# The first two attention blocks of an adaptive-norm layer, written out by hand in a new order

## The chip, the cores and the metric

The kernel runs on one core of one Trainium2 chip. The metric is the device time of one execution in microseconds (us), lower is better. The engines of a core are TensorE (PE in the rows; PEld is its weight load), VectorE (DVE), ScalarE (ACT), GpSimd (POOL) and SyncE (SP), which issues all DMAs here. Each has its own instruction queue, works it off in order, and meets the others at semaphores.

## What is computed

Two sequences of 4096 tokens, 512 channels. A layer normalisation, modulated by vectors derived from a conditioning input, feeds a linear recurrence ("attention"); its gated result is added to the input, and a second modulated normalisation feeds a feed-forward network.

```python
mod = (silu(c) @ wmod).reshape(2, 6, 1, -1)          # sa, ca, ga, sb, cb, gb
h = layernorm(x) * (1 + ca) + sa
xx = prev(h) - h                                     # prev: one token earlier
lin = lambda mix, W: (h + xx * mix) @ W.T
r, alpha, g = sigmoid(lin(x_r, W_r)), sigmoid(lin(x_a, W_a)), sigmoid(lin(x_g, W_g))
decay = exp(-softplus(lin(x_w, W_w))); k = tanh(lin(x_k, W_k)); v = lin(x_v, W_v)
state = state * decay + alpha * k * v                # scan over tokens
m = groupnorm(r * state) * gn_w + gn_b               # 16 groups of 32 channels
x = x + ga * (m * g @ W_out.T + b_out)
h = layernorm(x) * (1 + cb) + sb
x = x + gb * (relu(h @ W1 + b1) @ W2 + b2)
```

## The kernel before

The 8192 tokens are worked off in 16 blocks of 512, first all of attention, then all of the feed-forward part. Channels lie on partitions, so the 512 channels are 4 chunks of 128.

**Pieces.** A block of attention has six projections, in the order w, k, a, v, r, g (`PROJ`). Each needs its own mixture of the token and its predecessor, made chunk by chunk: 6 x 4 = 24 pieces. Below, (i, n) is piece n of block i: n = 0 to 3 is w, 4 to 7 k, 8 to 11 a, 12 to 15 v, 16 to 19 r, 20 to 23 g. For a piece ScalarE scales the previous token (`scale_prev`), VectorE adds the current one (`mix_piece`), ScalarE rounds the sum to the matmul's type (`hi_piece`) and VectorE forms what rounding left off (`lo_piece`). Weights are split in the same way, w_hi by ScalarE (`split_hi`), the residue w_lo by VectorE (`split_lo` for a whole weight, `quarter_lo` for a quarter). TensorE then runs three matmuls, hi x hi, hi x lo, lo x hi (lines 67 to 69), for each of four outputs: 12 matmuls a piece. Between r and g of a block stands the output projection of the block before it, 48 matmuls (`output`).

**Rings.** `hi` and `lo` have four slots (`HI_RING`), so a piece can be made ready only when TensorE has done with the piece four earlier. Of the mixed pieces three lie in memory (`F32_RING`). The projections go round six PSUM banks (`PROJ_BANKS`): output o of projection m may start when what was six outputs earlier has been taken out of its bank. Of a, k, w, r and g ScalarE does this with the activation function (`out_of_psum`), of v VectorE by the product itself (`use_v`).

**Order.** Nothing plans at run time. Each engine's order is written out by hand: `first_body` for block 0, a loop over `body` from block 1, `last_body` for block 15. VectorE's share of a block is: mixing and residues of 24 pieces, `use_a` and `use_v` (u = k a v), `scan`, `use_r`, the transpose `turn`, the group norm (`group_sum`, `group_center`, `group_variance`, `group_scale`, `turn_back`), `gate_y` and `y_lo_chunk` for the output projection, and statistics and transposes of the rows of the next block. GpSimd computes the reciprocal roots between `group_variance` and `group_scale`.

**Later modulation.** The modulation needed late (attention gate, scale, shift and gate of the second half) is summed alongside the blocks: 16 parts, each loaded by SyncE (`load_part`) and reduced by VectorE in two instructions (`sum_part`) that need the SiLU of the conditioning rows (`sig_rows` on ScalarE, `silu_of_rows` on VectorE). One part falls in each of blocks 1 to 12, two in blocks 13 and 14; `TURN` is the first block with two. `take_later` copies the finished shift and scale; `attention_gate` makes the gate.

## Time and profile before

| | |
|---|---|
| time, median of 3 runs | 2655.58 us (2654.64 to 2655.89) |
| the profiled execution: its own time / its span | 2655.53 / 2653.7 us |
| PE busy | 2631.0 us (99%), 11544 matmuls |
| VectorE busy | 1800.1 us (68%), 2859 instructions |
| ScalarE busy | 1119.0 us (42%) |
| GpSimd busy | 738.8 us (28%) |

The span is the time between the first and the last instruction of the profiled execution. A busy share of 99% says only that TensorE nearly always has a matmul under way; matmuls overlap, so a recorded matmul of 0.39 us may start 0.23 us after the one before it. In the rows of the timeline the first number is the start in us from the span's start, the second the duration; a bracket at the end is the idle time of the engine just before, and what ended it. `ps` is PSUM. In the program the residues of pieces carry the name of the tile they share with the weights, w_lo, and their `hi` the name w_hi; the line tells them apart (1071 is `lo_piece`, 1086 `quarter_lo`, 152 `split_lo`; 681 is `hi_piece`, 146 `split_hi`).

### The profile page before, as it was taken

To read this page: it belongs to the slowest core of one execution; us is meant where nothing else is said; L and a number is where in the kernel's file an instruction comes from. 1 tells how busy PE (TensorE), PEld (TensorE's weight loads), DVE (VectorE), ACT (ScalarE), POOL (GpSimd) and SP (SyncE) were. 2 spreads that over 40 slices of the span, in tenths; PEclk is the share of its full clock that TensorE was granted. 3 is DMA by queue.
4 is the path that set the end of the run, shared out by engine and by line. 5 is a ranking of instruction groups with operands and counts; after the bars stand their busy time and mean duration, and the time that the engine had idled before them with its cause. 6 is when DMAs were issued, how large, how long until landed. Compare 5 with 4: busy or idle time off the path is not lost.

```text
span 2653.7 us, 35458 instructions
## 1 busy us (share of the span) xinstructions
PE 2631.0 (99%) x11544; PEld 2162.2 (81%) x11544; DVE 1800.1 (68%) x2859; ACT 1119.0 (42%) x1823; POOL 738.8 (28%) x676
## 2 busy tenths in 40 slices
PE   8899999999999999999999999999999999999999
PEld 5688888888888888888888888888888888888887
DVE  6999899988999989989754445453544454445542
ACT  7667767776677777766311111111111111111111
POOL 1332113333321233321522222222222222223222
PEclk9999999999999999999999999999999999999999
DMA  5112111111111112134311121202120211122110
GB/s 197 28 48 51 51 32 43 48 39 47 47 51 51 32 40 53 39 103 127 91 49 48 31 63 47 63 16 63 48 62 16 63 54 56 18 61 61 50 32 16
DMA packets 321570, 141.87 MB, mean 53 GB/s; under 512 B 268800, under 2 KB 268928, under 8 KB 321536
## 3 DMA queue, kind: packets, MB, share of 16 engines
q1 hardware_dynamic: 321536, 141.46, 19.6%
q8 instruction: 17, 0.28, 0.0%
q14 instruction: 17, 0.14, 0.0%
HBM read 75.34 MB, written 33.57 MB: 41 GB/s over the span
## 4 chain that ended last, share of the span: by engine, by line
PE 95%; DVE 3%; issue 1%; ACT 1%; DMA 0%; SPq 0%; DVEq 0%; POOLq 0%; POOL 0%; ACTq 0%
PE ps L67 32%; PE ps L69 32%; PE ps L68 31%; DVE mixed_in L1066 1%; PE ps L601 1%; DVE w_lo L1071 0%; DMA wmod_y<-in_wmod 0%; DVE x2t L1105 0%; DVE w_lo L1086 0%; PE ps L567 0%; ACT w_hi L681 0%; DVE square_normed L1157 0%; DVE xn L1856 0%; DVE gates L1119 0%; DVE g_sum L1147 0%
## 5 line engine op out<-in xcount | busy, mean ns | idle before, releaser
L1904 POOL TENSOR_TENSOR hid_lo<-hid,hid_hi 128x512 fp32r<-128x512 f32 x256 | 379.4, 1482 | 975.1 <-DVE hid_hi L1827 975.0
L1750 ACT ACTIVATE hid<-ps,b 128x512 f32<-128x512 f32 x256 | 176.2, 688 | 1037.6 <-PE ps L69 1037.6
L67 PE MATMUL ps<-w_hi 128*128 128x512 f32 x1520 | 593.5, 390 | 9.3 <-DVE w_lo L1071 2.9
L69 PE MATMUL ps<-w_hi,w_lo 128*128 128x512 f32 x1520 | 592.1, 390 | 0.0
L68 PE MATMUL ps<-w_lo,w_hi 128*128 128x512 f32 x1520 | 592.0, 389 | 0.0
L1827 DVE CAST hid_hi<-hid 128x512 fp32r<-128x512 f32 x256 | 111.2, 434 | 707.1 <-PE ps L69 609.8
L67 PE MATMUL ps<-w_hi,hid_hi 128*128 128x512 f32 x1024 | 398.7, 389 | 0.7 <-POOL hid_lo L1904 0.6
L68 PE MATMUL ps<-w_lo,hid_hi 128*128 128x512 f32 x1024 | 398.4, 389 | 0.0
L69 PE MATMUL ps<-w_hi,hid_lo 128*128 128x512 f32 x1024 | 398.3, 389 | 0.0
L67 PE MATMUL ps<-h_hi,w_hi 128*128 128x512 f32 x1024 | 398.3, 389 | 0.0
L68 PE MATMUL ps<-h_lo,w_hi 128*128 128x512 f32 x1024 | 398.3, 389 | 0.0
L69 PE MATMUL ps<-h_hi,w_lo 128*128 128x512 f32 x1024 | 398.3, 389 | 0.0
L681 ACT ACTIVATE w_hi<-mixed_in 128x512 fp32r<-128x512 f32 x380 | 240.1, 632 | 274.5 <-PE ps L69 255.6
L67 PEld LDWEIGHTS ps<-w_hi 128*128 128x128 f32 x1520 | 285.6, 188 | 73.7 <-DVE w_lo L1071 3.3
L69 PEld LDWEIGHTS ps<-w_hi,w_lo 128*128 128x128 f32 x1520 | 285.6, 188 | 59.7
L68 PEld LDWEIGHTS ps<-w_lo,w_hi 128*128 128x128 f32 x1520 | 285.8, 188 | 58.8 <-issue 0.2
L1071 DVE TENSOR_TENSOR w_lo<-mixed_in,w_hi 128x512 fp32r<-128x512 f32 x380 | 262.0, 690 | 72.2 <-ACT w_hi L681 71.6
L1066 DVE SCALAR_TENSOR_TENSOR mixed_in<-hT,unmix,mixed_in 128x512 f32<-128x512 f32 x380 | 279.8, 736 | 0.1
L673 ACT ACTIVATE mixed_in<-hT,mix 128x512 f32<-128x512 f32 x380 | 271.8, 715 | 2.3 <-DVE w_lo L1071 2.3
L1498 POOL TENSOR_TENSOR g_var<-g_sum,share 128x16 f32<-128x16 f32 x64 | 33.6, 524 | 803.7 <-DVE g_sum L1147 803.7
L67 PEld LDWEIGHTS ps<-w_hi,hid_hi 128*128 128x128 f32 x1024 | 192.0, 187 | 41.6 <-POOL hid_lo L1904 1.3
L68 PEld LDWEIGHTS ps<-w_lo,hid_hi 128*128 128x128 f32 x1024 | 192.4, 188 | 40.0
(135 smaller groups left out, 3400.5 us busy)
## 6 DMA issues: line engine op xcount, KB each, us to landing
x2t<-in_x SPq DMA_DIRECT2D x31, 1024.0 KB, 5.1
o<-o_stage SPq DMA_DIRECT2D x64, 256.0 KB, 2.0
x2t<-turned SPq DMA_DIRECT2D x240, 64.0 KB, 2.3
xn<-o SPq DMA_DIRECT2D x15, 1024.0 KB, 6.2
xn<-hT SPq DMA_DIRECT2D x240, 64.0 KB, 2.3
out<-x2t SPq DMA_DIRECT2D x15, 1024.0 KB, 8.1
w_raw<-in_W SPq DMA_DIRECT2D x8, 1024.0 KB, 5.4
part_tile<-in_wmod_t SPq DMA_DIRECT2D x16, 256.0 KB, 2.6
```

The source lines that it names most:

```text
L67: pe.matmul(acc, a_hi, b_hi, start=first, stop=False)
L68: pe.matmul(acc, a_hi, b_lo, start=False, stop=False)
L69: return pe.matmul(acc, a_lo, b_hi, start=False, stop=last)
L601: last = pe.matmul(proj_bank(o), w_raw[:, 0, k, o * P:(o + 1) * P], piece_tile(0, k), start=k == 0, stop=k == KC - 1)
L673: act.activation(piece_tile(b, n), hT[:, c, 0:TOK], ACT.Copy, scale=mix[:, n:n + 1]).then_inc(prev_scaled, 1)
L681: act.activation(in_hi[:, n % HI_RING], mixed_in[:, n % F32_RING], ACT.Copy)\
L1066: dve.scalar_tensor_tensor(made, hT[:, c, 1:1 + TOK], unmix[:, n:n + 1], made, ALU.mult, ALU.add).then_inc(mix_ready, 1)
L1071: dve.tensor_tensor(in_lo[:, n % HI_RING], mixed_in[:, n % F32_RING], in_hi[:, n % HI_RING].bitcast(F32), ALU.subtract)\
L1498: pool.tensor_tensor(g_var[:, c, :], g_sum[:, c, :], share[:], ALU.mult)\
L1750: act.activation(hid[:, j % 2], up_bank[j % 2], ACT.Relu, bias=b1[:, j:j + 1])\
L1827: dve.tensor_copy(hid_hi[:, j % 2], hid[:, j % 2]).then_inc(hid_hi_set, 1)
L1904: pool.tensor_tensor(hid_lo[:, j % 2], hid[:, j % 2], hid_hi[:, j % 2].bitcast(F32), ALU.subtract).then_inc(hid_lo_set, 1)
```

## The change

Block 0 gets another order on ScalarE and VectorE; block 1, so far the first turn of the loop, is written out as `second_body`, and the loop starts at block 2. The second half of a loop body moves unchanged into a function of its own, `body_end`. Partial sums of the later modulation start in block 2, so the part numbers and `TURN` (13 before, 12 now) shift: one part in each of blocks 2 to 11, two in each of 12, 13 and 14. `take_later` runs after the loop instead of at `TURN`. The residue of g's weight is formed in quarters. TensorE's order is the same; it waits for all quarters of a weight in every projection behind v.

```diff
-    TURN = 1 + LATER.index("gate") * KC
+    TURN = LATER.index("gate") * KC
     def part_of(i):
-        return (i - 1,)
+        return (i - 2,)
     def parts_of(i):
-        return 2 * i - 1 - TURN, 2 * i - TURN
+        return 2 * i - TURN - 2, 2 * i - TURN - 1
...
-        with sp.Fori(1, TURN) as i:
+        body(1, ())
+        with sp.Fori(2, TURN) as i:
             body(i, part_of(i))
...
-                pe.wait_ge(w_ready[m], KC if m == V_AT + 1 else 1)
+                pe.wait_ge(w_ready[m], KC if m > V_AT else 1)
```

ScalarE in `first_body`:

```diff
             out_of_psum(i, 2, (2, 3))
+            pieces(i, 16, 18)
+            split_hi(0)
+            pieces(i, 18, 20)
             split_hi(NP)
-            split_hi(0)
+            pieces(i, 20, 22)
             sig_rows()
-            pieces(i, 16, 20)
-            pieces(i, 20, 23)
+            pieces(i, 22, 23)
...
-            out_of_psum(i, 5, range(KC))
-            group_square(i, 0)
-            group_square(i, 1)
+            out_of_psum(i, 5, (0, 1))
             hi_piece(i + 1, 2)
             scale_prev(i + 1, 4)
+            out_of_psum(i, 5, (2, 3))
             hi_piece(i + 1, 3)
             scale_prev(i + 1, 5)
-            group_square(i, 2)
```

ScalarE in `second_body`, up to v (i = 1, j = 0):

```diff
+            group_square(j, 0)
+            group_square(j, 1)
+            pieces(i, 4, 5)
+            out_of_psum(i, 0, (0, 1))
+            group_square(j, 2)
+            pieces(i, 5, 6)
+            out_of_psum(i, 0, (2, 3))
+            group_square(j, 3)
+            pieces(i, 6, 9)
+            out_of_psum(i, 1, (0, 1))
+            pieces(i, 9, 10)
+            out_of_psum(i, 1, (2, 3))
+            pieces(i, 10, 11)
+            group_affine(j, 0)
+            pieces(i, 11, 12)
+            group_affine(j, 1)
+            pieces(i, 12, 13)
+            out_of_psum(i, 2, (0, 1))
+            group_affine(j, 2)
+            pieces(i, 13, 14)
...
```

VectorE in `first_body`:

```diff
-            split_lo(5)
-            for c in range(KC):
-                if c == KC - 1:
-                    use_v(i, 0)
+            for c in range(2):
                 use_a(i, c)
-                if c == KC - 1:
-                    use_v(i, 1)
-                piece(i, 16 + c, lambda: quarter_lo(NP, c) if c < KC - 1 else None)
-            quarter_lo(NP, KC - 1)
+                piece(i, 16 + c)
+            for q in range(KC - 1):
+                quarter_lo(5, q)
+            use_v(i, 0)
+            use_a(i, 2)
+            use_v(i, 1)
+            piece(i, 18)
+            use_a(i, 3)
             use_v(i, 2)
             use_v(i, 3)
+            piece(i, 19)
+            quarter_lo(5, KC - 1)
             for c in range(KC):
-                piece(i, 20 + c, lambda: quarter_lo(0, c))
                 scan(i, c)
+                piece(i, 20 + c)
             keep_state(i)
+            for q in range(KC):
+                quarter_lo(0, q)
+            mix_piece(1, 0)
             for c in range(KC):
                 use_r(i, c)
                 turn(i, c, EXCHANGE)
-                if c == 1:
-                    mix_piece(1, 0)
-                elif c > 1:
-                    piece(1, c - 2)
+                piece(1, c)
                 if c > 0:
                     group_sum(i, c - 1)
```

The centring and the variances of block 0's group norm, and the SiLU, stood here; they go into VectorE's `second_body`:

```diff
+        def second_body():
+            i, j = 1, 0
+            group_center(j, 0)
+            group_sum(j, 3)
+            group_center(j, 1)
+            dve.wait_ge(x_in, 16 * (i + 2))
+            piece(i, 4, lambda: group_variance(j, 0))
+            group_center(j, 2)
+            piece(i, 5, lambda: group_variance(j, 1))
+            group_center(j, 3)
+            piece(i, 6, lambda: layer_norm_stats(i + 1, 0))
+            group_variance(j, 2)
+            piece(i, 7, lambda: layer_norm_stats(i + 1, 1))
+            group_variance(j, 3)
+            piece(i, 8, lambda: layer_norm_stats(i + 1, 2))
+            layer_norm_stats(i + 1, 3)
+            for c in range(KC):
+                piece(i, 9 + c, lambda: group_scale(j, c))
+                turn_back(j, c)
+            for c in range(KC - 1):
+                piece(i, 13 + c, lambda: gate_y(j, c))
+                if c > 0:
+                    turn_rows(i + 1, c - 1)
+                quarter_lo(NP, c)
+            use_a(i, 0)
+            piece(i, 16, lambda: turn_rows(i + 1, 2))
+            turn_rows(i + 1, 3)
+            quarter_lo(NP, 3)
+            use_a(i, 1)
+            use_v(i, 0)
+            use_v(i, 1)
+            piece(i, 17, lambda: gate_y(j, KC - 1))
...
+            silu_of_rows()
+            for n in range(20, PIECES):
+                piece(i, n)
+            scan(i, 0)
+            scan(i, 1)
+            body_end(i)
...
-        take_later()
         attention_gate()
         with dve.Fori(TURN, blocks - 1) as i:
             body(i, parts_of(i))
+        take_later()
```

From v on both engines follow the loop's order again, through `body_end`.

VectorE in block 0, from the last transposed row tile of block 1 (`turned<-x2t`) to the product with v that frees its first bank (`x2t<-x2t,ps`). `x2t<-x2t,gates` is `use_a`, `w_lo<-w_raw,w_hi` the residue of a weight. Before, the first two of three like groups that stand ahead of the product with v:

```order
L1058 STREAM_TRANSPOSE turned<-x2t 128x4x4x32
L152 TENSOR_TENSOR w_lo<-w_raw,w_hi 128x2048
L1091 TENSOR_TENSOR x2t<-x2t,gates 128x512
L1066 SCALAR_TENSOR_TENSOR mixed_in<-hT,unmix,mixed_in 128x512
L1086 TENSOR_TENSOR w_lo<-w_raw,w_hi 128x512
L1071 TENSOR_TENSOR w_lo<-mixed_in,w_hi 128x512
L1091 TENSOR_TENSOR x2t<-x2t,gates 128x512
```

And the same stretch of the changed kernel, whole:

```order
L1096 STREAM_TRANSPOSE turned<-x2t 128x4x4x32
L1129 TENSOR_TENSOR x2t<-x2t,gates 128x512
L1104 SCALAR_TENSOR_TENSOR mixed_in<-hT,unmix,mixed_in 128x512
L1109 TENSOR_TENSOR w_lo<-mixed_in,w_hi 128x512
L1129 TENSOR_TENSOR x2t<-x2t,gates 128x512
L1104 SCALAR_TENSOR_TENSOR mixed_in<-hT,unmix,mixed_in 128x512
L1109 TENSOR_TENSOR w_lo<-mixed_in,w_hi 128x512
L1124 TENSOR_TENSOR w_lo<-w_raw,w_hi 128x512 x3
L1135 TENSOR_TENSOR x2t<-x2t,ps 128x512
```

Before, a group of use, mixing, W_out quarter and residue comes three times and the whole residue of g's weight stands ahead of it; now two groups without a quarter and three quarters of g's residue stand there.

ScalarE at the same place, from the two copies of a out of PSUM (`gates<-ps`). `w_hi<-w_raw` is the split of a weight, `rows_sb<-o_stage` is `sig_rows`. Before:

```order
L716 ACTIVATE gates<-ps 128x512 x2
L146 ACTIVATE w_hi<-w_raw 128x2048 x2
L733 ACTIVATE rows_sb<-o_stage 128x1024
L681 ACTIVATE w_hi<-mixed_in 128x512
L673 ACTIVATE mixed_in<-hT,mix 128x512
```

In the changed kernel:

```order
L717 ACTIVATE gates<-ps 128x512 x2
L682 ACTIVATE w_hi<-mixed_in 128x512
L674 ACTIVATE mixed_in<-hT,mix 128x512
L682 ACTIVATE w_hi<-mixed_in 128x512
L674 ACTIVATE mixed_in<-hT,mix 128x512
L146 ACTIVATE w_hi<-w_raw 128x2048
L682 ACTIVATE w_hi<-mixed_in 128x512
```

Both splits and the sigmoid stood ahead of piece (0,16); the splits now stand behind (0,17) and (0,19), the sigmoid behind (0,21).

VectorE in block 1 of the changed kernel, from the third quarter of W_out's residue to the products with v (`g_sig<-square_normed,g_sig` is `gate_y`):

```order
L1124 TENSOR_TENSOR w_lo<-w_raw,w_hi 128x512
L1129 TENSOR_TENSOR x2t<-x2t,gates 128x512
L1104 SCALAR_TENSOR_TENSOR mixed_in<-hT,unmix,mixed_in 128x512
L1096 STREAM_TRANSPOSE turned<-x2t 128x4x4x32
L1109 TENSOR_TENSOR w_lo<-mixed_in,w_hi 128x512
L1096 STREAM_TRANSPOSE turned<-x2t 128x4x4x32
L1124 TENSOR_TENSOR w_lo<-w_raw,w_hi 128x512
L1129 TENSOR_TENSOR x2t<-x2t,gates 128x512
L1135 TENSOR_TENSOR x2t<-x2t,ps 128x512 x2
L1104 SCALAR_TENSOR_TENSOR mixed_in<-hT,unmix,mixed_in 128x512
L1201 TENSOR_TENSOR g_sig<-square_normed,g_sig 128x512
L1109 TENSOR_TENSOR w_lo<-mixed_in,w_hi 128x512
```

In the loop body before, the same place (register and ISA rows form the values to wait for):

```order
L1058 STREAM_TRANSPOSE turned<-x2t 128x4x4x32
L1090 ISA
L1091 TENSOR_TENSOR x2t<-x2t,gates 128x512
L1065 REGISTER_ALU
L1066 SCALAR_TENSOR_TENSOR mixed_in<-hT,unmix,mixed_in 128x512
L1071 TENSOR_TENSOR w_lo<-mixed_in,w_hi 128x512
L1168 TENSOR_TENSOR y_lo<-g_sig,y_hi 128x512
```

No weight residue stood there before, all rows were transposed and all four `gate_y` done ahead of piece 16; now two transposes, one quarter and one `gate_y` fall behind it.

## Rows read from the trace of the kernel before

**Rows 1.** Busy time by stretch: us, each engine's busy time (instructions), PE clock, DMA, GB/s.
```profile
60.00:80.00 20.00, 17.45 (x71) 13.96 (x70) 18.99 (x29) 12.01 (x17) 0.00 (x0) 0.91 0.35 53
...
100.00:120.00 20.00, 17.04 (x74) 13.79 (x75) 19.83 (x32) 14.39 (x25) 19.41 (x17) 1.00 0.00 1
```
**Rows 2.** Timeline of TensorE: start, duration, instruction, idle before and its end.
```profile
66.28 0.39 PE L67 MATMUL ps<-w_hi 128*128 128x512 f32 x1
...
70.35 0.79 PE L67 MATMUL ps<-w_hi 128*128 128x512 f32 x1 [2.55 <-DVE x2t L1097]
...
73.47 0.39 PE L68 MATMUL ps<-w_lo,w_hi 128*128 128x512 f32 x1
...
92.97 0.49 PE L67 MATMUL ps<-w_hi 128*128 128x512 f32 x1 [0.52 <-DVE w_lo L1071]
...
101.50 0.50 PE L67 MATMUL ps<-w_hi 128*128 128x512 f32 x1 [2.41 <-DVE w_lo L1071]
...
110.05 0.50 PE L67 MATMUL ps<-w_hi 128*128 128x512 f32 x1 [1.46 <-ACT decay L716]
...
122.75 0.50 PE L67 MATMUL ps<-w_hi 128*128 128x512 f32 x1 [1.52 <-ACT x2t L716]
...
154.22 0.39 PE L67 MATMUL ps<-w_hi,y_hi 128*128 128x512 f32 x1
```
**Rows 3.** Busy time by stretch, from `turn_rows(1, 3)` to `group_center(1, 1)`.
```profile
58.94:169.29 110.35, 101.82 (x437) 82.11 (x436) 106.02 (x165) 75.28 (x124) 23.41 (x25) 0.98 0.18 39
```
**Rows 4.** Timeline of VectorE, its waits from 58.94 to 169.29, first and last.
```profile
64.07 0.69 DVE L1071 TENSOR_TENSOR w_lo<-mixed_in,w_hi 128x512 fp32r<-128x512 f32 x1 [1.01 <-ACT w_hi L681]
...
168.68 0.69 DVE L1071 TENSOR_TENSOR w_lo<-mixed_in,w_hi 128x512 fp32r<-128x512 f32 x1 [0.32 <-ACT w_hi L681]
```
**Rows 5.** Timeline of VectorE, one row for each class of instruction.
```profile
58.94 2.25 DVE L152 TENSOR_TENSOR w_lo<-w_raw,w_hi 128x2048 fp32r<-128x2048 f32 x1
61.11 0.68 DVE L1091 TENSOR_TENSOR x2t<-x2t,gates 128x512 f32<-128x512 f32 x1
61.71 0.75 DVE L1066 SCALAR_TENSOR_TENSOR mixed_in<-hT,unmix,mixed_in 128x512 f32<-128x512 f32 x1
...
86.26 0.68 DVE L1119 TENSOR_TENSOR gates<-x2t,gates 128x512 f32<-128x512 f32 x1
86.98 0.71 DVE L1126 STREAM_TRANSPOSE turned<-gates 128x512 f32<-128x512 f32 x1
...
100.76 0.69 DVE L1071 TENSOR_TENSOR w_lo<-mixed_in,w_hi 128x512 fp32r<-128x512 f32 x1
...
103.82 1.22 DVE L1001 TENSOR_TENSOR rows_sb<-rows_sb,o_stage 128x1024 f32<-128x1024 f32 x1
...
119.46 0.68 DVE L996 SCALAR_TENSOR_TENSOR gates<-part_tile,rows_sb 128x512 f32<-128x512 f32 x1
...
148.77 1.28 DVE L1105 TENSOR_TENSOR_SCAN x2t<-decay,state,x2t 128x512 f32<-128x512 f32 x1
```
**Rows 6.** Timeline of ScalarE: k out of PSUM; square, hi and scaling in block 1.
```profile
122.13 1.06 ACT L716 ACTIVATE x2t<-ps 128x512 f32<-128x512 f32 x2
...
169.65 1.14 ACT L765 ACTIVATE square_normed<-turned 128x512 f32<-128x512 f32 x2
170.74 0.64 ACT L681 ACTIVATE w_hi<-mixed_in 128x512 fp32r<-128x512 f32 x1
171.28 0.71 ACT L673 ACTIVATE mixed_in<-hT,mix 128x512 f32<-128x512 f32 x1
```
**Rows 7.** Timeline of GpSimd, the last reciprocal root of block 0.
```profile
113.82 3.28 POOL L1504 TENSOR_TENSOR g_rstd<-g_var,half 128x16 f32<-128x16 f32 x1
```
**Rows 8.** Timeline: VectorE in blocks 2 and 13, TensorE in block 13.
```profile
190.44 0.70 DVE L1071 TENSOR_TENSOR w_lo<-mixed_in,w_hi 128x512 fp32r<-128x512 f32 x1 [1.35 <-ACT w_hi L681]
...
1017.95 0.24 DVE L1011 TENSOR_SCALAR modulation<-later 128x8 f32<-128x8 f32 x2
...
1038.43 0.50 PE L67 MATMUL ps<-w_hi 128*128 128x512 f32 x1 [0.78 <-ACT x2t L716]
```

More of the change, by code:

```diff
@@ L818, in first_body @@
             scale_prev(i + 1, 3)
-            out_of_psum(i, 5, range(KC))
-            group_square(i, 0)
-            group_square(i, 1)
+            out_of_psum(i, 5, (0, 1))
             hi_piece(i + 1, 2)
             scale_prev(i + 1, 4)
+            out_of_psum(i, 5, (2, 3))
             hi_piece(i + 1, 3)
             scale_prev(i + 1, 5)
-            group_square(i, 2)
+        def second_body():
[20 more added lines that the diff above has]
+            pieces(i, 13, 14)
+            out_of_psum(i, 2, (2, 3))
+            group_affine(j, 3)
+            layer_norm(i + 1, 0)
+            pieces(i, 14, 15)
+            layer_norm(i + 1, 1)
+            layer_norm(i + 1, 2)
+            pieces(i, 15, 16)
+            layer_norm(i + 1, 3)
+            body_end(i)
         def body(i, parts):
@@ L893, in scalar @@
         first_body()
-        with act.Fori(1, TURN) as i:
+        second_body()
+        with act.Fori(2, TURN) as i:
             body(i, part_of(i))
@@ L1084, in quarter_lo @@
             if q == 0:
-                dve.wait_ge(w_hi_set, m if m > 0 else NP + 1)
+                dve.wait_ge(w_hi_set, NP + 1 if m == NP else m if m > 0 else NP)
             dve.tensor_tensor(w_lo[:, m, q], w_raw[:, m, q], w_hi[:, m, q].bitcast(F32), ALU.subtract)\
@@ L1201, in first_body, with second_body @@
                 turn(i, c, EXCHANGE)
-                if c == 1:
-                    mix_piece(1, 0)
-                elif c > 1:
-                    piece(1, c - 2)
+                piece(1, c)
                 if c > 0:
                     group_sum(i, c - 1)
-            group_center(i, 0)
-            group_sum(i, 3)
-            group_center(i, 1)
-            group_variance(i, 0)
-            group_center(i, 2)
-            group_variance(i, 1)
-            piece(1, 2)
-            group_center(i, 3)
-            piece(1, 3)
-            group_variance(i, 2)
-            silu_of_rows()
+        def second_body():
+            i, j = 1, 0
+            group_center(j, 0)
[28 more added lines that the diff above has]
+            piece(i, 17, lambda: gate_y(j, KC - 1))
+            use_a(i, 2)
+            piece(i, 18, lambda: y_lo_chunk(j, 0))
+            use_a(i, 3)
+            piece(i, 19, lambda: y_lo_chunk(j, 1))
+            y_lo_chunk(j, 2)
+            y_lo_chunk(j, 3)
+            use_v(i, 2)
+            use_v(i, 3)
+            silu_of_rows()
+            for n in range(20, PIECES):
+                piece(i, n)
+            scan(i, 0)
+            scan(i, 1)
+            body_end(i)
         def body(i, parts):
@@ L1313, in vector @@
         first_body()
-        with dve.Fori(1, TURN) as i:
+        second_body()
+        with dve.Fori(2, TURN) as i:
             body(i, part_of(i))
-        take_later()
         attention_gate()
```

7 lines of the change are left out of this document (6 added, 1 removed).

## The prediction, made before the changed kernel ran

> **What bounds the kernel now.** I read the table of busy time by stretch first. TensorE has work in every slice, and between 140 us and the end almost nothing interrupts it; in the stretches from 60 to 140 us it is idle while VectorE is busy for 19 to 20 us of every 20 [rows 1]. So the only place where this change can act is the end of attention block 0 and block 1. TensorE's own rows there give the size. A matmul starts 0.2267 us after the one before it while nothing is missing. From the first matmul of piece (0,16) at 66.28 to the first of block 0's output projection at 154.22 it has 28 pieces of 12, 336 matmuls or 76.2 us; it takes 87.9. The loss is 11.8 us: waits of 2.55, 0.52, 2.41, 1.46 and 1.52, a slow restart of some 0.27 at each, one more short stop, and, behind the first wait, matmuls 0.43 us apart until 73.47. The last is a stretch at the lower of TensorE's two clocks (1.2 instead of 2.4 GHz; the granted clock of the stretch is 0.91) and costs 1.4 us, seven matmuls in 3.12 us instead of 1.6 [rows 1, 2].
>
> Who is late is named in the same rows: the product with v that frees a bank, two residues of pieces, and two ScalarE copies out of PSUM. All five hang on VectorE's queue, whose row for 58.94 to 169.29 us shows 106.0 us busy of 110.35 [rows 3]. Both ends can be found in the two kernels: at 58.94 VectorE has turned the last row tile of block 1 (the code ahead of it is the same), and 169.29 is the start of `group_center(1, 1)`. In between it waits for ScalarE six times, 3.7 us together, the first time for 1.01 us at 64.07, because ScalarE was splitting two weights and taking a sigmoid [rows 4].
>
> **The change, part by part.** An instruction of VectorE starts about 0.08 us before the recorded end of its predecessor, so a product or residue of 512 columns costs 0.60, the mixing 0.66, the scan 1.20, the modulation's SiLU 1.14, a use of r 0.72 (the transpose behind it waits for it), a transpose 0.63, one partial sum 0.60, the residue of a whole weight 2.17 [rows 5].
>
> What VectorE no longer does in this stretch: two partial sums of the later modulation, 1.2 us, which go to block 12. What it does more: g's weight residue is four instructions instead of one, 4 x 0.60 - 2.17 = 0.23. All else (W_out's residue from block 0 into block 1, w's from pieces 20 to 23 to behind `keep_state`, the SiLU from the end of block 0 to behind (1,19), the group sums) stays inside the stretch; it changes only who waits. So VectorE's work falls by 1.0 us only, to 105.0, and the rest must come from its waits and from the order.
>
> Block 0. ScalarE takes piece (0,16) ahead of the weight splits, so the wait of 1.01 goes. Counted from 58.94, `use_v(0, 0)` has ahead of it two uses of a, two pieces and three quarter residues, 5.5 us: it starts at about 64.5, where v's first bank is just complete, and the second at 65.8. TensorE needs them at 67.6 and 68.3. The wait of 2.55 goes, and with it the slow clock that followed: 4.2 us. Further pieces are ready 2 to 4 us early, block 1 starts at 66.28 + 8 x 2.72 = 88.0 (its first residue starts at 85.6), and W_w's residue ends at 83.0. The waits of 0.52 and 2.41 go as well.
>
> Block 1. Up to the residue of (1,4) VectorE has from 58.94: 23 plain instructions and 12 residues of pieces, 35 x 0.60 = 21.0 (21.1 with rounding); 13 mixings, 8.5; 4 scans, 4.8; 4 uses of r with their transposes, 5.4; `keep_state`, 0.1. That is 39.9 with its short waits, so 98.85. A residue reaches TensorE 0.74 after its start [rows 2, 5]; TensorE wants the piece at 98.92 and gets it at 99.6: a wait of 0.7. From there to the residue of (1,16): 12 residues, 20 other plain ones, 12 mixings, 7 transposes, 31.3 us, and two waits of about 1.0 for ScalarE, which holds `hi` of 13 and 14 behind a's sigmoid and the normalisation. It starts at 132.55, arrives at 133.3 and is due at 132.35: 0.95. Then W_out's last quarter stands ahead of `use_v(1, 0)`, which arrives at 135.6 for 134.75: 0.9. Piece (1,17) arrives at 138.1 for 137.1: 1.0. With 0.11 for each slow first matmul these four cost 4.0, and the output projection starts at 66.28 + 76.2 + 4.0 = 146.4.
>
> Block 1 into 2. VectorE now does the SiLU and the last four pieces before its scans, and it is later against TensorE than before by some 5 us. `group_center(1, 1)`, by the count with each class at its price, starts at 166.8; by the difference from before, 58.94 + 105.0 + 0.6 (idle time in pieces too small for a wait of their own) + 2.9 (the new waits) = 167.4. I take 167.2. ScalarE's queue has behind it, in this order, a square, `hi` (2,1), a scaling, `hi` (2,2), a scaling and only then g's copy out of PSUM: 0.72 until the square can start, then 0.53 + 2 x (0.54 + 0.61) = 2.8, and TensorE resumes 0.62 after such a copy starts [rows 2, 6]: 171.4. It needs that bank for the third output of piece (2,0), at 146.4 + 23.1 = 169.5. This is a fifth wait, 1.9 + 0.1. Bounds: nothing, if VectorE is 2 us earlier; 3.5 if it finds no time back.
>
> Sum: 11.8 - 4.0 - 2.0 = 5.8 us. In block 2 VectorE's remaining lateness is about 1.3 us, and a loop block has a wait of 1.35 in it [rows 8] that swallows this. Later, the sums moved out of block 1 make block 12 the first with two parts; it has the gate's arithmetic too, so the wait of 0.78 of block 13 comes one block earlier, but without the two small copies of `take_later` (0.24) [rows 8]: 0.15 gained. Blocks 13 and 14 carry two more sums each, 1.2 us, below the 1.35. SyncE only loses a load in block 1 and passes no new wait. GpSimd's chain is as before: it ends block 0's fourth rstd at 117.1 [rows 7], and `group_scale(0, 3)` now comes at 118.2, a margin of 1 us.
>
> So 6.0 us: 2655.53 - 6.0 = 2649.5 for the profiled execution (span 2647.7 and the same 1.8 around it). It lies 0.05 below the median of the runs shown, so the forecast is 2649.5 for the median as well.
>
> One rule is weighed here. The slow clock stood behind the longest wait, 2.55 us; behind 2.41 there was none [rows 2]. The Trainium skill, "TensorE: Matmul & The Clock Gate", Part 1, says that the throttled clock is the default state and activity releases it, and that how many matmuls run slow varies from run to run. By that rule a slow stretch could also fall behind several short waits and stay after the change. That no shorter wait in the rows has one behind it speaks against this; the rival below has its price.
>
> **The rivals.**
> (a) The fifth wait does not come: VectorE finds more time back behind (1,23), or ScalarE's waits of 1.0 shrink. For it: the two waits at 13 and 14 are my least sure numbers. Then the gain is 11.8 - 4.0 = 7.8, or 2647.6; if the block 1 waits shrink too, down to 2645.
> (b) More lateness goes into block 2 than its slack of 1.35, or block 1's waits are each half a microsecond longer, for instance because ScalarE's queue, not VectorE's, is late there: 1.5 to 4 us less, 2651 to 2653.5.
> (c) A stretch at the lower clock behind one of the new waits: 1.4 more, 2650.9.
> (d) The order does not matter, since VectorE's work is nearly the same: 1.0 from the work plus a little, 2654.5. Against it: 2.55 + 1.4 us were lost where VectorE had quarter residues ahead of a product that was due.
> (e) Slower: the lateness is not swallowed and every loop block repeats a wait before its ninth piece, where k's copy is only just in time. Place: the third output of piece 8 of blocks 2 to 12; price at block 13's size 0.9 each, 11 x 0.9 = 9.9, so 2659.4; it decides from 0.55 per block. Against it: the loop in the kernel before also began with VectorE behind and showed no such wait from block 2 to 12.
>
> **How the numbers follow.** Forecast 0.48 (own range 2648.2 to 2651), (a) 0.19, (b) 0.15, (c) 0.06, (d) 0.07, (e) 0.05. The range for 8 in 10 is 2646.5 to 2653: it takes in (a) with the bound of no fifth wait, (c) and most of (b). A difference of 0.2% is 5.3 us, about what can be told from no change, and the forecast lies only 0.8 beyond it. Faster by more: three quarters of the forecast, (a) and a little of (b), 0.58. Within: the rest of the forecast, (b), (c) and (d), 0.37. Slower: 0.05.
>
> **What would show it.** Right, step by step: TensorE without a wait from 60 to 98 us and a granted clock of 1.0 there; its first wait at (1,4), under 1 us; three around 133 to 138 us; the first output matmul near 146.4; then one wait for g's copy near 170; the wait at 1038 moved to about 956. VectorE busy about 105 us between the same two instructions. The prediction is wrong if the wait for the bank of v in block 0 stays, if TensorE waits over 2 us at one place in block 1, or if waits recur from block 3 on.

## The result and the profile after

The changed kernel takes 2648.86 us (median of 14 runs, 2648.45 to 2650.18), beside 2654.97 for the kernel before in the same comparison (14 runs, 2654.42 to 2656.36). The ratio is 0.9977, 95% interval 0.9970 to 0.9984. That is 6.1 us or 0.23%; the forecast was 2649.5, 6.0 us below its base. A later comparison, with its own runs of both kernels, gave the same ratio of 0.9977.

The profiled execution has a span of 2646.7 us (2653.7 before). The share of TensorE is 99% in both, so the page's first table shows nothing. The busy times by stretch do. The columns are those of [rows 1]: the stretch and its length, then busy time and instructions of TensorE, its weight loads, VectorE, ScalarE and GpSimd, then the granted clock, the DMA share and GB/s. The last line is the answer to [rows 3], between the same two instructions of VectorE.

```profile
60.00:80.00 20.00, 20.00 (x90) 16.53 (x90) 20.00 (x31) 14.98 (x22) 0.00 (x0) 1.00 0.34 53
80.00:100.00 20.00, 19.56 (x87) 15.89 (x86) 19.86 (x32) 14.23 (x25) 1.60 (x3) 1.00 0.16 53
100.00:120.00 20.00, 20.00 (x90) 16.57 (x89) 19.90 (x34) 15.36 (x27) 19.24 (x20) 1.00 0.01 1
120.00:140.00 20.00, 17.78 (x75) 13.40 (x74) 17.84 (x30) 15.76 (x26) 0.99 (x3) 1.00 0.17 27
140.00:160.00 20.00, 19.88 (x88) 15.97 (x87) 19.47 (x29) 12.25 (x21) 0.00 (x0) 1.00 0.28 66
160.00:180.00 20.00, 19.36 (x86) 15.72 (x85) 19.45 (x32) 13.85 (x25) 11.88 (x9) 1.00 0.21 66
58.36:166.29 107.93, 105.15 (x458) 84.92 (x457) 104.86 (x163) 75.99 (x125) 21.83 (x25) 1.00 0.18 37
```

From 60 to 80 us TensorE went from 17.45 to 20.00 us busy and its granted clock from 0.91 to 1.00; from 100 to 120 us it went from 17.04 to 20.00. Most of what is left is in the stretch from 120 to 140. VectorE's work between the two instructions is 104.86 us instead of 106.02, about as counted, and the stretch is 2.4 us shorter. TensorE gains more than that, 6.3 us up to the third output of (2,0), because it also follows VectorE more closely there: from the start of `group_center(1, 1)` to that output it was 8.05 us (169.29 to 177.34) and is 4.16 (166.29 to 170.45). So 2.4 us of the gain come from a shorter queue, and 3.9 from a margin that the old order left unused.

TensorE's timeline, with every bracketed stop between 60 and 200 us, the first output matmul at 146.00, the largest stop without a bracket at 151.72, and the one stop of block 12. Columns: start, duration, instruction, and in the bracket the idle time before it and what ended it. These answer [rows 2] and the last row of [rows 8].

```profile
98.95 0.49 PE L67 MATMUL ps<-w_hi 128*128 128x512 f32 x1 [0.44 <-DVE w_lo L1109]
...
132.92 0.49 PE L67 MATMUL ps<-w_hi 128*128 128x512 f32 x1 [0.72 <-DVE w_lo L1109]
...
135.24 0.50 PE L67 MATMUL ps<-w_hi 128*128 128x512 f32 x1 [0.66 <-DVE x2t L1135]
...
137.70 0.50 PE L67 MATMUL ps<-w_hi 128*128 128x512 f32 x1 [0.81 <-DVE w_lo L1109]
...
146.00 0.39 PE L67 MATMUL ps<-w_hi,y_hi 128*128 128x512 f32 x1
...
151.72 0.50 PE L67 MATMUL ps<-w_hi,y_hi 128*128 128x512 f32 x1
...
170.45 0.50 PE L67 MATMUL ps<-w_hi 128*128 128x512 f32 x1 [0.64 <-ACT g_sig L717]
...
955.15 0.50 PE L67 MATMUL ps<-w_hi 128*128 128x512 f32 x1 [0.68 <-ACT x2t L717]
```

All five waits of [rows 2] are gone (2.55, 0.52, 2.41, 1.46 and 1.52 us), and with the first the matmuls 0.43 us apart behind it. In their place stand stops below one microsecond of listed idle time. From the first matmul of (0,16), here at 65.71, to the first output matmul are 80.29 us instead of 87.94, for the same 76.2 us of matmuls: a loss of 4.1 instead of 11.8. From there to the third output of (2,0) it was 23.12 us before (154.22 to 177.34) and is 24.45 now: 1.3 us given back.

The idle time in brackets understates a stop. Counted from start to start, less the usual 0.2267, with the 0.10 by which the second matmul behind it is late too, the loss at 98.95 is 0.70 us for a bracket of 0.44. All losses below are counted that way.

### The profile page after: what moved, and what is told of

The parts are those of the page before. It is cut to its first block, busy times and chain, and to the rows that moved or that the text cites. A ratio compares the mean times of both kernels' runs of the same rounds, so it can differ in the third digit from the quotient of the medians.

```text
span 2646.7 us, 35312 instructions
## 1 busy us (share of the span) xinstructions
PE 2630.5 (99%) x11544; PEld 2161.0 (82%) x11544; DVE 1800.5 (68%) x2862; ACT 1118.2 (42%) x1823; POOL 738.6 (28%) x676
## 4 chain that ended last, share of the span: by engine, by line
PE 93%; DVE 4%; issue 1%; ACT 1%; DMA 0%; POOLq 0%; POOL 0%; DVEq 0%; ACTq 0%; SPq 0%
PE ps L67 31%; PE ps L69 31%; PE ps L68 31%; DVE mixed_in L1104 1%; DVE w_lo L1109 1%; PE ps L568 0%; DVE x2t L1143 0%; DVE w_lo L1124 0%; ACT w_hi L682 0%; DVE gates L1157 0%; DVE w_lo L152 0%; DVE x2t L1129 0%; DVE g_sum L1174 0%; ACT w_hi L146 0%; ACT mixed_in L674 0%
## 5 line engine op out<-in xcount | busy, mean ns | idle before, releaser
L69 PEld LDWEIGHTS ps<-h_hi,w_lo 128*128 128x128 f32 x1024 | 192.4, 188 | 40.0
```

Source lines behind the costliest of these rows:

```text
L69: return pe.matmul(acc, a_lo, b_hi, start=False, stop=last)
```

## The experiments

Each comparison has its own runs of the kernel before: 2655.07 us (31 runs) for the first four, 2655.59 (22 runs) for the others. In the last four, on another chip than the first four, the changed kernel takes 2649.6 us; their expectations start from 2648.9, so what counts there is the difference from the changed kernel.

**The order of block 0 alone.** From the kernel before; block 1 and the later modulation are untouched. Only VectorE's side is shown; ScalarE's block 0 gets its new order too (with the split of W_out ahead of that of w), and W_out's quarters stay in block 0.

```diff
+            for c in range(2):
+                use_a(i, c)
+                piece(i, 16 + c)
+            for q in range(KC - 1):
+                quarter_lo(5, q)
+            use_v(i, 0)
+            use_a(i, 2)
+            use_v(i, 1)
+            piece(i, 18)
...
+                piece(i, 20 + c, lambda: quarter_lo(NP, c))
+            keep_state(i)
+            for q in range(KC):
+                quarter_lo(0, q)
```

> The kernel before with the new order in block 0 alone; block 1 is still the first turn of the loop, its partial sums, the SiLU and W_out's residue stay where they were counted before (W_out's quarters in pieces 20 to 23 of block 0). Theory (VectorE's queue sets the end of the stretch, TensorE's waits only show it): the wait of 2.55 us for v's bank and the slow clock behind it go, but the same VectorE work then makes TensorE wait later, at (1,4) for 5 us or more; the whole is only 1 us faster than before (VectorE's one wait of 1.01 us for ScalarE is gone), 2654.0. Rival (each wait of TensorE that is removed is won): 2655 - 4.2 = 2650.8.

It took 2654.18 us (11 runs), ratio 0.9997 (0.9988 to 1.0006): no difference that these runs resolve. In the trace it is 109.98 us from the first matmul of (0,16) to the third output of (2,0), 1.1 less than in the kernel before, which is the theory's 1 us. Here is its TensorE, every bracketed stop from 60 us to the end of block 1, with the rows where the slow matmuls begin and end; then its VectorE ahead of the residue that TensorE waited for.

```profile
88.57 0.49 PE L67 MATMUL ps<-w_hi 128*128 128x512 f32 x1 [0.50 <-DVE w_lo L1074]
...
97.42 0.50 PE L67 MATMUL ps<-w_hi 128*128 128x512 f32 x1 [0.17 <-DVE w_lo L1074]
...
105.27 0.49 PE L67 MATMUL ps<-w_hi 128*128 128x512 f32 x1 [4.83 <-DVE w_lo L1074]
...
105.88 0.63 PE L69 MATMUL ps<-w_hi,w_lo 128*128 128x512 f32 x1
106.31 0.63 PE L67 MATMUL ps<-w_hi 128*128 128x512 f32 x1
...
108.88 0.79 PE L67 MATMUL ps<-w_hi 128*128 128x512 f32 x1 [1.09 <-ACT decay L716]
...
112.75 0.39 PE L67 MATMUL ps<-w_hi 128*128 128x512 f32 x1
```
```profile
102.07 0.68 DVE L1150 TENSOR_REDUCE g_sum<-square_normed 128x16 f32<-128x512 f32 x1
102.66 1.21 DVE L1004 TENSOR_TENSOR rows_sb<-rows_sb,o_stage 128x1024 f32<-128x1024 f32 x1
103.79 0.74 DVE L1069 SCALAR_TENSOR_TENSOR mixed_in<-hT,unmix,mixed_in 128x512 f32<-128x512 f32 x1
104.46 0.68 DVE L1074 TENSOR_TENSOR w_lo<-mixed_in,w_hi 128x512 fp32r<-128x512 f32 x1
```

The stop for v's bank in block 0 is gone here too. But the lateness was only carried along: VectorE finishes block 0's mean subtractions and variance sums and the SiLU, and only then comes the residue of (1,4), for which TensorE stands still for 4.83 us. From 105.88 until 112.5 the matmuls are 0.43 us apart, which is the 1.2 GHz level of the clock; the granted clock from 100 to 120 us is 0.83. So the new order of block 0 is worth about 1 us without the new order of block 1, which takes this work in between the pieces. Block 1's order alone was not run.

**ScalarE's splits first, as before.** From the changed kernel; VectorE's order is the new one.

```diff
-            pieces(i, 16, 18)
-            split_hi(0)
-            pieces(i, 18, 20)
             split_hi(NP)
-            pieces(i, 20, 22)
+            split_hi(0)
             sig_rows()
-            pieces(i, 22, 23)
+            pieces(i, 16, 20)
+            pieces(i, 20, 23)
```

> The changed kernel with ScalarE's two weight splits and the sigmoid ahead of piece (0,16) again, VectorE's order as changed. Theory: hi of (0,16) comes 4.6 us later, VectorE waits 3.5 to 4 us in front of the residue of (0,16); as everything behind is VectorE's queue, nearly all of it reaches the end: 2652.5 (2652 to 2653), TensorE waits again for v's bank, by about 1.5 us, and longer at (1,4). Rival (ScalarE's order is hidden by the ring of four pieces): no change, 2648.9.

2652.81 us (11 runs), ratio 0.9991 (0.9982 to 1.0000); the changed kernel has 0.9977 in its own comparison. The theory's 2652.5 holds. VectorE and TensorE in block 0, and TensorE in block 1 up to (1,5):

```profile
63.70 0.69 DVE L1107 TENSOR_TENSOR w_lo<-mixed_in,w_hi 128x512 fp32r<-128x512 f32 x1 [3.81 <-ACT w_hi L682]
```
```profile
68.72 0.50 PE L67 MATMUL ps<-w_hi 128*128 128x512 f32 x1 [1.29 <-DVE x2t L1133]
69.92 0.50 PE L67 MATMUL ps<-w_hi 128*128 128x512 f32 x1 [0.24 <-DVE x2t L1133]
...
103.06 0.49 PE L67 MATMUL ps<-w_hi 128*128 128x512 f32 x1 [1.36 <-DVE w_lo L1107]
```

In the kernel before this wait for ScalarE was 1.01 us [rows 4], because a whole weight's residue stood in front of it. With the new VectorE order nothing stands there and it is 3.81. From the first matmul of (0,16) to the third output of (2,0) it takes 108.66 us where the changed kernel takes 104.74. So without ScalarE's moved lines 3.9 of the 6.3 us are lost. That is their worth beside the new VectorE order; beside the old one they were not tried, and the shares of the two engines need not add up.

**The partial sums back in block 1.** The changed kernel, with the later modulation from block 1 and the SiLU ahead of the loop over pieces 9 to 12, since the sums need it.

```diff
-    TURN = LATER.index("gate") * KC
+    TURN = 1 + LATER.index("gate") * KC
...
+            silu_of_rows()
             for c in range(KC):
-                piece(i, 9 + c, lambda: group_scale(j, c))
+                mix_piece(i, 10 + c)
+                group_scale(j, c)
+                if c >= KC - batches:
+                    sum_part(i, 0, c - (KC - batches))
+                lo_piece(i, 9 + c)
                 turn_back(j, c)
```

> The changed kernel with the later modulation from block 1 again: two partial sums among pieces (1,11) and (1,12), the SiLU (1.14 us) ahead of (1,9) instead of behind (1,19), TURN 13. Theory: 2.3 us more of VectorE's work ahead of (1,13), but VectorE waits there for ScalarE for 1.21 and 0.95 us, which takes nearly all of it in; TensorE waits at (1,10) to (1,12) instead of (1,16) and (1,17), and the wait for g's bank in block 2 gets shorter, because the SiLU is no longer in front of it: 2648 to 2649.5, no slower than the changed kernel by more than 0.5. Rival (moving the sums out of block 1 won their 1.2 us and the SiLU's delay): 2650 to 2651.

2649.06 us (10 runs), ratio 0.9977 (0.9968 to 0.9987): the same as the changed kernel. Four of TensorE's stops in block 1, the one at g's bank, and the stop of the first block with two parts, which is block 13 again:

```profile
122.62 0.49 PE L67 MATMUL ps<-w_hi 128*128 128x512 f32 x1
...
128.51 0.50 PE L67 MATMUL ps<-w_hi 128*128 128x512 f32 x1 [0.17 <-DVE w_lo L1109]
...
135.31 0.49 PE L67 MATMUL ps<-w_hi 128*128 128x512 f32 x1 [0.72 <-DVE w_lo L1109]
...
137.62 0.50 PE L67 MATMUL ps<-w_hi 128*128 128x512 f32 x1 [0.67 <-DVE x2t L1135]
...
171.69 0.50 PE L67 MATMUL ps<-w_hi 128*128 128x512 f32 x1
...
1032.60 0.50 PE L67 MATMUL ps<-w_hi 128*128 128x512 f32 x1 [0.67 <-ACT x2t L717]
```

Its stops lie elsewhere, but lose as much. The sums and the SiLU are taken some 30 us earlier and make three small new stops between 119 and 129 us (0.08, 0.39 and 0.43 us from start to start); the output projection has none and g's bank one of 0.28, where the changed kernel loses 0.45 and 0.91. From (1,4) to block 3 the sum is 5.2 us, in the changed kernel 5.35. So the start of the later modulation in block 2 is not where the time came from. The two sums and the SiLU were moved together, and the run doesn't tell what each is worth. Its last wait tells one more thing: it is 0.67 in block 13 with `take_later` behind the loops, as it is 0.68 in block 12 of the changed kernel; in the run of block 0's order alone, with `take_later` ahead of block 13 as before, it is 0.77. The 0.1 us is the place of `take_later`, not the number of the block.

**ScalarE's second square behind `hi` of (2,1).** The changed kernel, block 1 only.

```diff
-            group_square(i, 1)
+            if not isinstance(i, int):
+                group_square(i, 1)
             hi_piece(i + 1, 1)
             scale_prev(i + 1, 3)
+            if isinstance(i, int):
+                group_square(i, 1)
```

> The changed kernel with one instruction of ScalarE moved: in block 1 the square of chunk 1, which waits for VectorE's centring, stands behind hi and the scaling of (2,1), (2,3) instead of ahead of them. Theory (the wait for g's bank is the chain centring, square, hi, scaling, hi, scaling, copy): the chain loses 1.15 us, the wait of 0.64 with its slow restart goes, 0.8 us faster, 2648.1. Rival (VectorE is late anyway and TensorE waits for the residue of (2,1) instead): 2648.9.

2649.01 us (10 runs), ratio 0.9976 (0.9967 to 0.9986). The median can't tell this from the changed kernel; the timeline can. ScalarE of the changed kernel, then of this one, both from the square to g's copy, and TensorE of this one:

```profile
167.01 0.63 ACT L766 ACTIVATE square_normed<-turned 128x512 f32<-128x512 f32 x1 [0.81 <-DVE turned L1180]
...
169.83 1.05 ACT L717 ACTIVATE g_sig<-ps 128x512 f32<-128x512 f32 x2
```
```profile
168.96 0.62 ACT L766 ACTIVATE square_normed<-turned 128x512 f32<-128x512 f32 x1
169.99 0.63 ACT L682 ACTIVATE w_hi<-mixed_in 128x512 fp32r<-128x512 f32 x1 [0.41 <-DVE mixed_in L1107]
...
171.23 1.07 ACT L717 ACTIVATE g_sig<-ps 128x512 f32<-128x512 f32 x2
```
```profile
171.86 0.50 PE L67 MATMUL ps<-w_hi 128*128 128x512 f32 x1 [0.32 <-ACT g_sig L717]
```

Both the theory and its rival missed: TensorE still waits for g's copy, not for the residue of (2,1). ScalarE's wait of 0.81 for the mean subtraction is gone and one of 0.41 for a mixing of VectorE has come; the stop loses 0.3 us instead of all of it. Moving ScalarE's order only changed which of VectorE's results came too late.

**The changed kernel once more.**

> The changed kernel once more, as it is. All theories: 2648.9 us beside a kernel before of 2655.0. What it is run for is the part of a span that no step of the change explains: the first matmul of piece (0, 16) stood at 66.28 us before and at 65.71 after, 0.57 us apart, although nothing ahead of it was moved. If that is the start of the transfers, which differs from run to run, it stands elsewhere again in this run, by some tenths of a us, and the stops of TensorE behind it repeat: four in block 1 of 0.4 to 0.8 us, the first output matmul 80.3 us behind (0, 16), and one stop of 0.6 us at the third output of (2, 0). If it belongs to the change, it is 65.7 us again.

2649.6 us (11 runs), ratio 0.9977 (0.9968 to 0.9986). Its stop at (1,4) is at 99.39 instead of 98.95, its first matmul of (0,16) at 66.12 instead of 65.71, and behind it each stop up to g's bank stands at the same distance within 0.01 us and loses as much within 0.06. Its first output matmul is 80.33 us behind (0,16), as expected. So 0.4 us of such a start differ between two profiles of one kernel, and the 0.57 us by which the first profile of the changed kernel was ahead of before at (0,16) can't be counted as a gain of the change.

**W_out's quarters in VectorE's waits.** The changed kernel, with all four taken ahead of the residues of (1,13) and (1,14).

```diff
-            for c in range(KC - 1):
-                piece(i, 13 + c, lambda: gate_y(j, c))
-                if c > 0:
-                    turn_rows(i + 1, c - 1)
-                quarter_lo(NP, c)
+            piece(i, 13, lambda: (gate_y(j, 0), quarter_lo(NP, 0), quarter_lo(NP, 1)))
+            piece(i, 14, lambda: (gate_y(j, 1), quarter_lo(NP, 2), quarter_lo(NP, 3)))
+            turn_rows(i + 1, 0)
+            piece(i, 15, lambda: gate_y(j, 2))
+            turn_rows(i + 1, 1)
...
-            quarter_lo(NP, 3)
```

> The changed kernel with the four quarter residues of W_out moved into the two places of block 1 where VectorE waited for ScalarE: two ahead of the residue of (1, 13), where it waited 1.21 us, two ahead of that of (1, 14), where it waited 0.95 us; none later. Nothing is added or left out. Theory (the stops of TensorE from 128 to 138 us are VectorE's lateness, and of its work 2.2 us are standing still): with 2.4 us of work in the place of the waits VectorE is about 1.8 us earlier from (1, 15) on, the stops before (1, 16), v and (1, 17), together 2.3 us start to start, shrink to some 0.5 us, and the kernel takes 2648.9 - 1.8 = 2647.1 us. Rival (ScalarE's halves are what is late there, and it stays as late, so VectorE waits behind the quarters as long in sum): 2648.9 us with the waits elsewhere. A third way: the quarters push (1, 13) or (1, 14) late, a new stop of up to 0.5 us stands there, and 2647.6 us.

2647.56 us (7 runs), ratio 0.9970 (0.9959 to 0.9982), 2.0 us below the changed kernel of the same comparison. VectorE at (1,13) and (1,14) in the changed kernel, then here, with TensorE's bracketed stops here up to 200 us:

```profile
121.87 0.69 DVE L1109 TENSOR_TENSOR w_lo<-mixed_in,w_hi 128x512 fp32r<-128x512 f32 x1 [1.21 <-ACT w_hi L682]
...
125.38 0.69 DVE L1109 TENSOR_TENSOR w_lo<-mixed_in,w_hi 128x512 fp32r<-128x512 f32 x1 [0.95 <-ACT w_hi L682]
```
```profile
120.99 1.28 DVE L1124 TENSOR_TENSOR w_lo<-w_raw,w_hi 128x512 fp32r<-128x512 f32 x2
122.30 0.69 DVE L1109 TENSOR_TENSOR w_lo<-mixed_in,w_hi 128x512 fp32r<-128x512 f32 x1
...
124.18 1.29 DVE L1124 TENSOR_TENSOR w_lo<-w_raw,w_hi 128x512 fp32r<-128x512 f32 x2
125.81 0.69 DVE L1109 TENSOR_TENSOR w_lo<-mixed_in,w_hi 128x512 fp32r<-128x512 f32 x1 [0.33 <-ACT w_hi L682]
```
```profile
99.35 0.49 PE L67 MATMUL ps<-w_hi 128*128 128x512 f32 x1 [0.47 <-DVE w_lo L1109]
...
136.41 0.50 PE L67 MATMUL ps<-w_hi 128*128 128x512 f32 x1 [0.83 <-DVE w_lo L1109]
...
169.17 0.50 PE L67 MATMUL ps<-w_hi 128*128 128x512 f32 x1 [0.62 <-ACT g_sig L717]
```

ScalarE was hardly later for it: the residues of (1,13) and (1,14) start 22.95 and 26.46 us behind TensorE's stop at (1,4), in the changed kernel 22.92 and 26.43. What was behind them is gone: that of (1,17) starts 36.32 us behind it (135.67) instead of 38.01 (136.96), which is the three quarters at 0.57 that no longer stand between; the fourth had its place in the second wait already. TensorE loses 1.6 us less. In sum the theory holds, with 1.6 for 1.8 in the trace, and no new stop came at (1,13) or (1,14). By place it was off. The stops at (1,16) and v shrink to 0.19 and 0.35 us and the small one at (1,15) goes, but the one at (1,17) stays whole, 0.83 listed and 1.10 lost. VectorE is 1.7 us less late at every one of these deadlines; what TensorE loses in sum follows the lateness at the last of them, and the earlier stops only show how it builds up.

**The mean subtraction first.** The changed kernel, block 1 only.

```diff
             group_center(i, 0)
             group_sum(i, 3)
+            if isinstance(i, int):
+                group_center(i, 1)
             piece(i + 1, 0)
-            group_center(i, 1)
-            group_variance(i, 0)
+            if not isinstance(i, int):
+                group_center(i, 1)
+                group_variance(i, 0)
             piece(i + 1, 1)
+            if isinstance(i, int):
+                group_variance(i, 0)
```

> The changed kernel with VectorE's second mean subtraction of block 1 ahead of the mixing of (2, 1) and the residue of (2, 0), and its first variance sum behind the residue of (2, 1); both engines do the same work. Theory (the one stop at the third output of (2, 0) hangs on the chain from this subtraction over ScalarE's square and halves to the sigmoid that frees g's bank): the chain starts 1.3 us earlier, ScalarE's wait of 0.81 us goes, the stop of 0.64 us (0.8 start to start) goes with it, and the kernel takes 2648.9 - 0.8 = 2648.1 us, with no new wait above 0.3 us. Rival (as moving ScalarE's square did, it only makes ScalarE wait for the mixing of (2, 1) or (2, 2) instead): the stop shrinks by 0.3 us or less, 2648.6 to 2648.9 us.

2648.92 us (9 runs), ratio 0.9975 (0.9965 to 0.9984), by the medians 0.7 us below the changed kernel, which these intervals don't resolve. The stop at g's bank is gone. TensorE has a new one, and ScalarE shows why:

```profile
192.91 0.50 PE L67 MATMUL ps<-w_hi 128*128 128x512 f32 x1 [0.44 <-ACT x2t L717]
```
```profile
191.56 0.82 ACT L770 ACTIVATE square_normed<-square_normed,gn_wb 128x512 f32<-128x512 f32 x1 [1.13 <-DVE square_normed L1195]
192.28 1.07 ACT L717 ACTIVATE x2t<-ps 128x512 f32<-128x512 f32 x2
```

k's copy, for which the third output of (2,8) waits, stands in ScalarE's queue behind an operation that waits for a transpose of VectorE. The same wait of 1.13 us is in the changed kernel, where TensorE came late enough not to need the copy. Counted from the stop at (1,4), that transpose starts 91.01 us behind it here and 91.21 in the changed kernel: VectorE is 0.2 us earlier, TensorE comes 0.9 earlier and gives 0.7 back 22 us later. Neither the theory (0.8) nor its rival (ScalarE waits for a mixing at g's bank) had this; the gain in the trace is 0.2.

**Both moves.**

> Both moves together: W_out's quarters in VectorE's waits of block 1, and the mean subtraction ahead of the mixing of (2, 1). Theory (the two stops have separate causes and their gains add): 2648.9 - 1.8 - 0.8 = 2646.3 us; of the stops of the changed kernel between (0, 16) and block 3 only those at (1, 4) and some 0.5 us in block 1 stay. Rival (what VectorE wins in block 1 is asked back at g's bank, since TensorE comes there earlier by as much): the second move is worth nothing behind the first, 2647.1 us. If ScalarE is the bound in both places: 2648.9 us.

2647.10 us (6 runs), ratio 0.9968 (0.9956 to 0.9980), the best of all kernels here and 2.5 us below the changed kernel beside it. The theory said 2.6 below, its rival 1.8; that the rival's 2647.1 was met to the digit is chance, since the changed kernel is 0.7 us higher in this comparison. The medians speak for the theory, but by the trace the kernel is 2.0 us below the repeat of the changed one, and the second move adds only 0.4 of its 0.8, between the two. The stop at g's bank is gone, against the rival; the stop at (2,8), which neither had, comes here too:

```profile
136.63 0.50 PE L67 MATMUL ps<-w_hi 128*128 128x512 f32 x1 [0.81 <-DVE w_lo L1109]
...
190.95 0.50 PE L67 MATMUL ps<-w_hi 128*128 128x512 f32 x1 [0.37 <-ACT x2t L717]
```

TensorE's losses in us, each the sum of start-to-start distances over 0.2267. The last column needs no such counting: it is the time from the stop at (1,4) to the stop in block 12, two rows of each trace.

| kernel | (1,4) | (1,15) to (1,17), v | output | g's bank | (2,8) | sum | (1,4) to block 12 |
|---|---|---|---|---|---|---|---|
| changed | 0.70 | 3.29 | 0.45 | 0.91 | 0 | 5.35 | 856.20 |
| changed, again | 0.73 | 3.27 | 0.48 | 0.85 | 0 | 5.33 | 856.33 |
| square behind `hi` | 0.72 | 3.27 | 0.47 | 0.57 | 0.09 | 5.12 | 856.20 |
| quarters in the waits | 0.73 | 1.61 | 0.48 | 0.90 | 0 | 3.72 | 854.78 |
| mean subtraction first | 0.71 | 3.26 | 0.43 | 0 | 0.71 | 5.11 | 856.10 |
| both moves | 0.69 | 1.59 | 0.45 | 0 | 0.63 | 3.36 | 854.35 |

Taken as differences from the repeat of the changed kernel, the two ways agree within 0.15 us for every kernel; from its first profile they differ by up to 0.23, and the two profiles of that one kernel differ by 0.13 themselves. Against the repeat the medians of the last three show 0.5 us more than the trace each. So a statement on half a microsecond rests on the trace, and over the whole stretch a difference below 0.2 us is not told by it either.

## Why the prediction was right, and where it was not

**The bound.** Right: the whole loss sat between (0,16) and the third output of (2,0), and nearly all of it came through VectorE's queue, which in its turn waits for ScalarE. Of the 111.06 us there (66.28 to 177.34) 104.74 are left, 6.3 us less, where the sum had 5.8. Another 0.1 is block 12, and the remaining 0.57 of the 7.0 between the two spans is the start. So the trace gained 0.4 more than the forecast's 6.0; that the medians are 6.1 apart is a closer hit than the steps earn.

**Block 0.** Right. No stop up to 98 us, granted clock 1.00. `use_v(0, 0)` starts 5.51 us behind VectorE's anchor (63.87 - 58.36), 5.5 in the count; (1,0)'s first residue starts at 84.89, which is 85.5 on the clock of the kernel before, for 85.6. The experiments add two things. The 4.2 us of v's bank are not won by block 0 alone; there they came back in block 1 as a stop of 4.83 with its slow stretch. And for ScalarE's moved lines the prediction names only VectorE's wait of 1.01, while beside the new VectorE order they are worth 3.9.

**Block 1.** Right in place, and in sum: 4.0 predicted, 4.1 measured. The four stops were set at 0.81, 1.06, 1.01 and 1.11 with the slow first matmul and measure 0.70, 0.98, 0.93 and 1.08. A fifth small one before (1,15), 0.30, was not seen; it makes up for the four being up to a tenth smaller each. VectorE's two waits for ScalarE were put at about 1.0 each and are 1.21 and 0.95. One sum behind this is not right as written. From the residue of (1,4) at 98.85, 31.3 us of work and 2.0 of waits lead to 132.15, not to the 132.55 that was used; and the instructions listed give 31.5 at their prices, not 31.3. Followed as written, all the later arrivals would be 0.4 earlier, and the 4.0 would be 3.6. The residue of (1,16) starts at 132.14, which is 132.71 on the clock of the kernel before: the work between is 31.85, since a few instructions there start up to 0.75 us apart, and the waits are 2.16. So the 4.0 was hit in part by luck.

**Into block 2: the term that was mis-sized.** The prediction set 1.9 + 0.1 for g's bank. The stop is there, with ScalarE's square, halves and scalings ahead of g's copy in the order it gave, but it loses 0.9. Three parts of the difference can be read. The first, 0.35, is the start of `group_center(1, 1)`: the count by class said 166.8, the difference from before 167.4, and 167.2 was taken; it is 166.29, on the clock of the kernel before 166.86. VectorE's third and last wait in the stretch and that start:

```profile
150.24 0.69 DVE L1109 TENSOR_TENSOR w_lo<-mixed_in,w_hi 128x512 fp32r<-128x512 f32 x1 [0.32 <-ACT w_hi L682]
...
166.29 0.69 DVE L1180 SCALAR_TENSOR_TENSOR turned<-g_sum,turned 128x512 f32<-128x512 f32 x1
```

The waits are 1.21, 0.95 and 0.32, together 2.5, where 2.9 were set; that is most of what the difference from before was too late by. Its 0.6 for small pieces of idle time was right (107.93 - 104.86 - 2.48 = 0.59). The count by class left those out (58.94 + 105.0 + 2.9 = 166.8) and had the waits 0.4 too long, so it came out right because two errors of about half a microsecond cancel.

The second is TensorE's own place. TensorE starts its output projection at 146.57 on that clock, 0.17 later than set. The third is a stop in the output projection at 151.72 that the prediction doesn't have, with a smaller one behind it, 0.45 in all. The output's third part waits for ScalarE's copy of the first, which stands in ScalarE's queue behind the last halves of block 1 and four projection copies; TensorE resumes 0.67 us behind its start:

```profile
151.05 0.61 ACT L782 ACTIVATE o_stage<-ps 128x512 f32<-128x512 f32 x1
```

From `group_center(1, 1)` to TensorE it is 4.16 us, where 4.2 was predicted. In all 1.3 us were given back between the output projection and (2,0), for 2.0.

**Block 2 and later.** That no lateness went on into block 2 is right for the changed kernel, where TensorE has no stop from 171 us to the end of block 11. But the reason given, a slack of 1.35, was too generous by place: in the runs with the mean subtraction first, where TensorE lost 0.9 us less up to (2,0), (2,8) stopped for 0.6 to 0.7. The stop at g's bank had been hiding that one. In block 12 the stop came where it was put (955.15 for about 956) and is 0.1 smaller for 0.15; the block's number has no part in it, only `take_later`.

**The clock rule.** No stretch at the lower clock stands behind any of the changed kernel's stops, all under 0.85 us in brackets, and rival (c) did not come. Such a stretch did come in the run with block 0's order alone, behind 4.83 us of idle time: matmuls 0.43 us apart from the third one on, for 6.6 us with a second stop in them. Behind 2.55 us it was 3.1 us, from the first matmul on [rows 2]. The Trainium skill, "TensorE: Matmul & The Clock Gate", Part 1, has the throttled clock as the default that activity releases, and a number of slow matmuls that varies from run to run. The traces agree so far as both slow stretches stand behind the longest idle times; whether their length varies between runs of one kernel they don't show.

**The rivals.** (a), no fifth stop, did not come; the run with the sums in block 1 has it down to 0.28 and is no faster for it, since it stops more often before. (b) did not come: three of block 1's four stops are a tenth smaller than set and none half a microsecond longer, and none is in block 2. (d), order doesn't matter, is refuted for the whole change: VectorE has 1.2 us less to do, and 6.1 are gained. Half of the change does come out near its 2654.5: 2654.2 us with block 0's order alone. (e) did not come: block 12's is the first stop behind the third output of (2,0).

## What to carry to other kernels

When an engine is late against another, count its queue between two instructions that both kernels share, class by class, and keep three terms apart: the work, the waits, and the small pieces of idle time between instructions (0.6 us in 108 here). The work was right to 0.1 us; the waits were the uncertain term, and a total that fits can hide errors that cancel. Here reordering one block only moved the lateness to the next deadline, so write the order up to the last deadline at once. Where the late engine still waits for a third one, work of no near deadline belongs in front of exactly that wait: three of four such residues, 1.7 us of work, were worth 1.6 us of TensorE's time. A stop that is taken away can uncover the next one: here it came 22 us later and gave back 0.6 to 0.7 us of 0.9.

## What was not expected of the hardware

The prediction had read from the kernel before that a stop of TensorE costs some 0.27 us more than its bracket, and that holds down to short ones (0.44 listed, 0.70 lost; 0.72 and 0.98; 0.81 and 1.08). What was not expected is that stops too short for a bracket, 0.1 to 0.3 us from start to start, cost the late second matmul too, 0.10 us each. And (0,16) starts at 65.71 us in one profile of the changed kernel and at 66.12 in the other. Over all ten traces, in which nothing ahead of it was moved, it lies between 65.71 and 67.40. The idle time ahead of the first matmuls, for weights of the modulation, differs with it: 5.2 us in one wait in the first profile, 6.6 in two in the second, 8.1 in two in the trace with 67.40. That it is the cause is not shown.
